# A mixture of experts that sends half of its tokens through sorted blocks

### What does this kernel compute?

```python
def _L3_ffn_ref(input, Wg, W1, b1, W2, b2):          # E = 8, D = 128, H = 256, TOP_K = 2
    logits = jnp.einsum('bsd,de->bse', input, Wg)
    probs = jax.nn.softmax(logits, axis=-1)
    top_vals, top_idx = jax.lax.top_k(probs, TOP_K)
    top_vals = top_vals / jnp.sum(top_vals, axis=-1, keepdims=True)
    onehot = jax.nn.one_hot(top_idx, E, dtype=input.dtype)
    mask = jnp.sum(onehot, axis=2)
    scores = jnp.sum(onehot * top_vals[..., None], axis=2)
    xm = input[None] * jnp.moveaxis(mask, -1, 0)[..., None]
    h = jax.nn.relu(jnp.einsum('ebsd,edh->ebsh', xm, W1) + b1[:, None, None, :])
    y = jnp.einsum('ebsh,ehd->ebsd', h, W2) + b2[:, None, None, :]
    return jnp.sum(y * jnp.moveaxis(scores, -1, 0)[..., None], axis=0)
...
x = x + 0.5 * _L3_ffn_ref(_layernorm(x, axis=-1), ...)
x = x + _L3_attn_ref(_layernorm(x, axis=-1), ...)    # retention, 16 heads of 8 values
x = x + 0.5 * _L3_ffn_ref(_layernorm(x, axis=-1), ...)
```

### Which lines change?

In the first mixture of layer 3 groups 0 and 1 stay dense (32 units). Groups 2 and 3, 1024 tokens with two choices each, go through 23 blocks of 128 slots, which are worked on between unit 22 and unit 23 of the dense ones. VectorE works out each token's two slots; GpSimd scatters the normalized rows to them in DRAM with 16 indirect DMAs; SyncE loads the sorted rows back in three parts, fills the ring of weights (w1, w2 and b1 of a block's expert) and stores the blocks' results; GpSimd gathers them by token with 16 indirect DMAs. The results of groups 2 and 3 are added to x, and groups 1 to 3 normalized and turned, inside the projections of retention. The sorted rows in DRAM are zeroed once. The second mixture of layer 3 stays dense.

```diff
-        self.hidden_mm = k.counted("moe_hidden_mm", groups * self.units)
-        self.hidden = k.counted("moe_hidden", groups * self.units)
-        self.y_mm = k.counted("moe_y_mm", groups * self.units)
-        self.y_used = k.counted("moe_y_used", groups * NE)
+        self.hidden_mm = k.counted("moe_hidden_mm", groups * self.units + blocks)
+        self.hidden = k.counted("moe_hidden", groups * self.units + 2 * blocks)
+        self.y_mm = k.counted("moe_y_mm", groups * self.units + blocks)
+        self.y_used = k.counted("moe_y_used", groups * NE + blocks)
+        self.sorted = None
+        if cut is not None:
+            self.up_mm, self.halves, self.down_mm, self.y_out = (
+                Signal(v.sem, v.start + at) for v, at in ((self.hidden_mm, cut), (self.hidden, cut), (self.y_mm, cut),
+                                                         (self.y_used, cut // nf)))
+            self.hidden_mm, self.hidden, self.y_mm, self.y_used = (
+                Split(v.sem, v.start, at, extra) for v, at, extra in (
+                    (self.hidden_mm, cut, blocks), (self.hidden, cut, 2 * blocks), (self.y_mm, cut, blocks),
+                    (self.y_used, cut // nf, blocks)))
+            self.sorted = Sorted(k, w, first)
...
+        if n == s.cut:
+            sorted_tensor(pe, k, s, s.sorted)
+            hidden(n)
+        if n + 1 < s.groups * S and n + 1 != s.cut:
             hidden(n + 1)
...
+            if s.sorted is not None and i == s.PREFIX_UNIT:
+                sorted_prefix(pe, k, s.sorted)
...
+            if s.cut is not None and (g * NE + e) * nf == s.cut:
+                sorted_vector(dve, st, k, s, s.sorted)
+            if s.sorted is not None and (g, e) == s.places_at():
+                sorted_places(dve, st, k, s.sorted)
...
+class Sorted:
+    GROUPS = 2
+    T0, TS = GROUPS * GT, NT - GROUPS * GT
+    TOKENS = TS * P
+    CHOICES = 2 * TS
+    BLOCKS = (2 * TOKENS + NE * (P - 1)) // P
+    RING, XRING = 6, 3
+    PACKS = (BLOCKS + GT - 1) // GT
+    CHUNKS = ((0, 1), (1, 3), (3, PACKS))
+    MADE = 5
+    MASKS, EXPERTS, SLOTS = 1, 2, 3
...
+def sorted_sync(sp, k, m, s):
+    w = s.w
+    x_back, y_rows = (v.rearrange("(b p) d -> p b d", p=P) for v in (w.x_sorted, w.y_sorted))
+    if s.first:
+        zero = k.zeros[:, 0:2 * D].bitcast(F32)
+        sp.dma_start(x_back, zero.unsqueeze(1).broadcast_to([P, s.BLOCKS, D])).then_inc(s.cleared.sem, 16)
+    def fill(b):
+        r, filled = b % s.RING, s.filled[b % s.RING]
+        e = sp.value_load(s.experts[0:1, b:b + 1], min_val=0, max_val=NE - 1)
+        if b >= s.RING:
+            sp.wait_ge(m.down_mm.sem, m.down_mm.at(b - s.RING + 1))
+        sp.dma_start(s.ring[:, r, 0:2 * P], w.w1_in[:, bass.ds(e, 1), :].rearrange("p a f -> p (a f)"))\
+            .then_inc(filled.sem, 16)
+        sp.dma_start(s.ring[:, r, 2 * P:], w.w2_in[:, bass.ds(e, 1), :, :].rearrange("p a f d -> p (a f d)"))\
+            .then_inc(filled.sem, 16)
+        sp.dma_start(s.b1[:, r, :], w.b1_in[:, bass.ds(e, 1), :].rearrange("p a f -> p (a f)"))\
+            .then_inc(filled.sem, 16)
+    def store(c):
+        blocks = slice(c * GT, c * GT + s.pack(c))
+        sp.wait_ge(m.y_out.sem, m.y_out.at(blocks.stop))
+        sp.dma_start(y_rows[:, blocks, :], s.yb[:, blocks, :]).then_inc(s.stored.sem, 16)
+    sp.wait_ge(s.listed.sem, s.listed.at(s.EXPERTS))
+    for b in range(s.RING):
+        fill(b)
+    sp.wait_ge(s.scattered.sem, s.scattered.at(16 * s.CHOICES))
+    for (c0, c1), come in zip(s.CHUNKS, s.x_back):
+        blocks = slice(c0 * GT, min(c1 * GT, s.BLOCKS))
+        sp.dma_start(s.xg[:, blocks, :], x_back[:, blocks, :]).then_inc(come.sem, 16)
+    for b in range(s.RING, s.BLOCKS):
+        fill(b)
+        if (b - s.RING) % GT == GT - 1:
+            store((b - s.RING) // GT)
+    for c in range((s.BLOCKS - s.RING) // GT, s.PACKS):
+        store(c)
+def sorted_pool(pool, k, m, s):
+    pool.wait_ge(m.norm.rows.sem, m.norm.rows.at(1))
+    if m.mixed is not None:
+        pool.wait_ge(*m.mixed)
+    pool.memset(s.below, 1.0).then_inc(s.made.sem, 1)
+    pool.memset(s.ones, 1.0).then_inc(s.made.sem, 1)
+    pool.wait_ge(s.made.sem, s.made.at(2))
+    pool.affine_select(out=s.below, in_=s.below, compare_op=ALU.is_ge, fill=0.0, base=-1, pattern=[[1, P]],
+                       channel_multiplier=-1).then_inc(s.made.sem, 1)
+    pool.iota(s.numbers, pattern=[[1, s.BLOCKS]], base=0, channel_multiplier=0, allow_small_or_imprecise_dtypes=True)\
+        .then_inc(s.made.sem, 1)
+    pool.iota(s.steps, pattern=[[P, s.TS]], base=0, channel_multiplier=0, allow_small_or_imprecise_dtypes=True)\
+        .then_inc(s.made.sem, 1)
+    def place(c, t):
+        return bass.IndirectOffsetOnAxis(ap=s.slot_i[:, c * s.TS + t:c * s.TS + t + 1], axis=0)
+    if s.first:
+        pool.wait_ge(s.cleared.sem, s.cleared.at(16))
+    pool.wait_ge(m.norm.rows.sem, m.norm.rows.at(NG))
+    pool.wait_ge(s.listed.sem, s.listed.at(s.SLOTS))
+    for t in range(s.TS):
+        for c in range(2):
+            pool.indirect_dma_start(s.w.x_sorted, place(c, t), k.xn[:, s.T0 + t, :], None)\
+                .then_inc(s.scattered.sem, 16)
+    pool.wait_ge(s.stored.sem, s.stored.at(16 * s.PACKS))
+    for t in range(s.TS):
+        for c in range(2):
+            pool.indirect_dma_start(s.y_rows[:, c, t, :], None, s.w.y_sorted, place(c, t))\
+                .then_inc(s.y_in[t // GT].sem, 16)
...
+def sorted_places(dve, st, k, s):
+    n, TS = s.BLOCKS, s.TS
+    dve.wait_ge(s.listing.sem, s.listing.at(1))
+    before = k.ps[:, 7, 0:(TS + 1) * NE].rearrange("p (t e) -> p t e", e=NE)
+    a, b = s.pads[:, 0, :], s.pads[:, 1, :]
...
+    dve.tensor_scalar(s.experts, s.count, float(NE - 1), None, ALU.min).then_inc(s.listed.sem, 1)
+    st.done(dve.tensor_reduce(s.slot, s.prod.rearrange("p c t e -> p (c t) e"), AX.X, ALU.add))
+    dve.tensor_copy(s.slot_i, s.slot).then_inc(s.listed.sem, 1)
+    st.done(dve.tensor_tensor(s.prod, s.sel, k.comb[:, s.T0:, :].unsqueeze(1).broadcast_to([P, 2, TS, NE]), ALU.mult))
+    st.done(dve.tensor_reduce(s.gates, s.prod.rearrange("p c t e -> p (c t) e"), AX.X, ALU.add))
...
+def sorted_tensor(pe, k, m, s):
+    def rows_in(c):
+        chunk = next(i for i, (c0, c1) in enumerate(s.CHUNKS) if c < c1)
+        pe.wait_ge(s.x_back[chunk].sem, s.x_back[chunk].at(16))
+        if c >= 2:
+            pe.wait_ge(s.xT_out.sem, s.xT_out.at(c - 1))
+        for j in range(s.pack(c)):
+            ins = pe.transpose(k.ps[:, 6 + c % 2, j * P:(j + 1) * P], s.xg[:, c * GT + j, :], k.ident[:, :])
+        ins.then_inc(s.xT_ps.sem, 1)
+    def up(b):
+        filled, ring = s.filled[b % s.RING], s.ring[:, b % s.RING, :]
+        pe.wait_ge(s.xT_out.sem, s.xT_out.at(b // GT + 1))
+        pe.wait_ge(filled.sem, filled.at(48 * (b // s.RING + 1)))
+        if b < 2:
+            pe.wait_ge(m.hidden.sem, m.hidden.at(m.cut - 1 + b))
+        else:
+            pe.wait_ge(m.halves.sem, m.halves.at(2 * (b - 1)))
+        at = b % (s.XRING * GT) * P
+        for f in range(2):
+            ins = pe.matmul(k.ps[:, b % 2, f * P:(f + 1) * P], ring[:, f * P:(f + 1) * P], s.xT[:, at:at + P],
+                            start=True, stop=True)
+        ins.then_inc(m.up_mm.sem, 1)
+    def down(b):
+        if b < 4:
+            pe.wait_ge(m.y_used.sem, m.y_used.at(m.cut // m.nf - 3 + b))
+        else:
+            pe.wait_ge(m.y_out.sem, m.y_out.at(b - 3))
+        for f in range(2):
+            pe.wait_ge(m.halves.sem, m.halves.at(2 * b + f + 1))
+            ins = pe.matmul(k.ps[:, 2 + b % 4, 0:D], m.w.h[:, b % 2, f * P:(f + 1) * P],
+                            s.ring[:, b % s.RING, (2 + f) * P:(3 + f) * P], start=(f == 0), stop=(f == 1))
+        ins.then_inc(m.down_mm.sem, 1)
+    pe.wait_ge(s.listed.sem, s.listed.at(s.SLOTS))
+    rows_in(0)
+    rows_in(1)
+    up(0)
+    for b in range(s.BLOCKS):
+        if b + 1 < s.BLOCKS:
+            up(b + 1)
+        if b % GT == 1 and b // GT + 2 < s.PACKS:
+            rows_in(b // GT + 2)
+        down(b)
+    pe.wait_ge(m.halves.sem, m.halves.at(2 * s.BLOCKS))
+    pe.wait_ge(m.y_out.sem, m.y_out.at(s.BLOCKS))
+def sorted_scalar(act, k, m, s):
+    for b in range(s.BLOCKS):
+        act.wait_ge(m.up_mm.sem, m.up_mm.at(b + 1))
+        if b < 2:
+            act.wait_ge(m.y_mm.sem, m.y_mm.at(m.cut - 1 + b))
+        else:
+            act.wait_ge(m.down_mm.sem, m.down_mm.at(b - 1))
+        for f in range(2):
+            at = slice(f * P, (f + 1) * P)
+            act.activation(m.w.h[:, b % 2, at], k.ps[:, b % 2, at], m.func, bias=s.b1[:, b % s.RING, f:f + 1])\
+                .then_inc(m.halves.sem, 1)
+    act.wait_ge(m.down_mm.sem, m.down_mm.at(s.BLOCKS))
+def sorted_vector(dve, st, k, m, s):
+    def turned(c):
+        at = slice(c % s.XRING * GW, c % s.XRING * GW + s.pack(c) * P)
+        dve.wait_ge(s.xT_ps.sem, s.xT_ps.at(c + 1))
+        if c >= s.XRING:
```

(167 more changed lines are left out.)

### Where does the old version spend its time?

One profiled execution on the slowest core, in us unless ns is written; L12 is line 12 of the kernel. 1 busy time (PEld: TensorE's weight loads), 2 busy tenths in 40 slices (PEclk: granted clock), 3 DMA queues, 4 the chain that ended last, 5 costly groups with the idle time before them and its releaser, 6 DMA issues.

```text
span 2115.9 us, 38587 instructions
## 1 busy us (share of the span) xinstructions
PE 1973.3 (93%) x13048; PEld 1236.0 (58%) x13048; DVE 1468.8 (69%) x4158; ACT 1013.1 (48%) x1898; POOL 266.8 (13%) x412
## 2 busy tenths in 40 slices
PE   7999999998999789999999999998997899998898
PEld 3523333333678656666666665788674577775576
DVE  6689999994656557676767676465657655878876
ACT  4347777675334445555555554345434333332233
POOL 2252112120017300000000000074000000000000
PEclk9989999999999899999999999999999999999999
DMA  6210000000026400000000000256200000000000
GB/s 239 29 67 29 23 26 25 23 23 24 16 68 202 148 1 2 1 0 0 0 0 0 0 1 1 76 142 201 79 1 1 1 1 1 1 1 2 1 1 20
DMA packets 62910, 78.06 MB, mean 37 GB/s; under 512 B 18954, under 2 KB 36637, under 8 KB 62016
## 3 DMA queue, kind: packets, MB, share of 16 engines
q1 hardware_dynamic: 57536, 67.18, 10.0%
q0 software_dynamic: 4672, 8.99, 1.8%
q10 hardware_dynamic: 576, 0.26, 0.1%
HBM read 64.14 MB, written 10.88 MB: 35 GB/s over the span
## 4 chain that ended last, share of the span: by engine, by line
PE 83%; DVE 7%; ACT 4%; issue 3%; DMA 1%; SPq 1%; ACTq 0%; POOL 0%; DVEq 0%; POOLq 0%
PE ps L456 13%; PE ps L434 12%; PE ps L1042 7%; PE ps L1076 6%; PE ps L2770 6%; PE ps L2733 6%; PE ps L2754 5%; PE ps L1059 4%; PE ps L839 3%; PE ps L851 3%; PE ps L1026 2%; PE ps L1088 2%; ACT arena L1233 1%; PE ps L1048 1%; PE ps L373 1%
## 5 line engine op out<-in xcount | busy, mean ns | idle before, releaser
L456 PEld LDWEIGHTS ps<-l_w,arena 128*128 128x128 f32 x2560 | 335.7, 192 | 162.2 <-issue 144.7
L3020 DVE TENSOR_REDUCE arena<-ps 128x1 f32<-128x512 f32 x512 | 325.9, 685 | 37.7 <-PE ps L2733 37.7
L456 PE MATMUL ps<-l_w,arena 128*128 128x128 f32 x2560 | 339.4, 276 | 6.4 <-ACT arena L507 4.9
L434 PE MATMUL ps<-xnT,l_w 128*128 128x512 f32 x640 | 332.3, 602 | 3.0 <-ACT xnT L265 3.0
L2925 ACT ACTIVATE arena<-ps 128x1024 f32<-128x1024 f32 x256 | 252.6, 1023 | 100.0 <-PE ps L2754 99.3
L1322 DVE TENSOR_REDUCE arena<-ps 128x1 f32<-128x128 f32 (+7 forms) x256 | 178.7, 750 | 159.9 <-PE ps L1048 159.9
L589 DVE SCALAR_TENSOR_TENSOR x<-ps,comb,x 128x128 f32<-128x128 f32 x576 | 162.2, 344 | 151.6 <-PE ps L456 149.7
L507 ACT ACTIVATE arena<-ps,l_b 128x512 f32<-128x512 f32 x192 | 131.8, 687 | 218.2 <-PE ps L434 217.8
L1241 ACT ACTIVATE arena<-ps 128x512 f32<-128x512 f32 (+1 forms) x192 | 85.5, 489 | 231.6 <-PE ps L1059 231.6
L1233 ACT ACTIVATE arena<-ps,arena 128x128 f32<-128x128 f32 (+7 forms) x256 | 187.2, 746 | 18.8 <-DVE arena L1322 18.8
L2733 PE MATMUL ps<-arena 72*128 72x512 bf16 x512 | 183.5, 387 | 1.8 <-DVE arena L3020 1.1
(11 more groups left out here) (444 smaller groups left out, 2652.3 us busy)
## 6 DMA issues: line engine op xcount, KB each, us to landing
arena<-in_l_w SPq DMA_DIRECT2D x124, 256.0 KB
l_w<-in_l_w SPq DMA_DIRECT2D x2, 2048.0 KB, 14.1
l_w<-in_l_w SPq DMA_DIRECT2D x4, 1024.0 KB, 12.4
arena<-s_parts_q SPq DMA_DIRECT2D x28, 144.0 KB
arena<-s_parts_k SPq DMA_DIRECT2D x28, 144.0 KB
arena<-l_y_rows SPq DMA_DIRECT2D x12, 256.0 KB
s_parts_q<-arena SPq DMA_DIRECT2D x6, 256.0 KB, 3.3
s_parts_k<-arena SPq DMA_DIRECT2D x2, 768.0 KB, 4.7
```

The lines of the kernel that those rows point to most:

```text
L434: pe.matmul(k.ps[:, n % 2, :], w.w1[:, e, f * P:(f + 1) * P], k.xnT[:, g * GW:(g + 1) * GW], start=True, stop=True).then_inc(s.hidden_mm.s ...
L456: ins = pe.matmul(k.ps[:, 2 + e % 4, j * P:(j + 1) * P], w.h[:, n % 2, j * P:(j + 1) * P], w.w2[:, e, f, :], start=(f == 0 and j == 0), st ...
L3020: dve.tensor_reduce(s.nm2[:, place, qt, half:half + 1], k.ps[:, bank, :], AX.X, ALU.max, negate=True)\
```

### How long did it take before?

| | |
|---|---|
| median of three runs | 2117.54 us (2115.57 to 2117.7) |
| the profiled execution's own time | 2117.6 us |
| its span | 2115.9 us |
| TensorE busy | 1973.3 us, 93% |
| VectorE busy | 1468.8 us, 69% |
| ScalarE busy | 1013.1 us, 48% |
| GpSimd busy | 266.8 us, 13% |
| TensorE in the chain that ended last | 83% |
| first mixture of layer 3 | about 1787 to 1900 us |
| projections of retention | about 1901 to 1922 us |

### What happened to the run time?

Run time stayed within half a per cent, up by 0.47%.

The changed kernel takes 2126.57 us (median of 8 runs, 2122.32 to 2131.41), the kernel before 2116.54 us (median of 8, 2113.89 to 2119.45). The ratio is 1.0047 with an interval of 1.0033 to 1.0061: the change costs about 10 us, and the time lies 1.6 us above the forecast range.

The account below looks back on a forecast made before the run. TensorE was taken to bound the dense mixture, VectorE the blocks and retention. The mixture gains 56 - 31 - 10.5, about 14.5 us; projections lose about 11.5; so 2117.5 - 3 = 2114.5 us, between 2102 and 2125.

Parts of the forecast that it names:

- The path removed: First mixture of layer 3: dropping the 32 dense units of groups 2 and 3 takes 56 us off TensorE's path.
- 31 us for the 23 blocks: Sorted blocks in layer 3's first mixture: VectorE sets the pace, about 1.35 us a step with its wait, 31 us.
- strongest way to the slower side: Three fills per block, or the scatter, arrive late: blocks take 1.7 us each, 8 us more, 2123 us; slower overall 0.25.
- The scatter and its wait: Before the blocks: slots 2.7 us, sixteen transfers at 1.27 us; TensorE waits, with transposes and refilling, about 7 us.
- holding up and resuming the dense units: Dense units around the blocks: work on slots holds TensorE up by 1.5 us, resuming costs 2 us.
- Retention: Retention's projections lengthen by about 11.5 us, as VectorE takes on norms of groups 1 and 2 and two joins.
- four terms of 3.3 us less 2: VectorE in retention: two norms and two joins, 3.3 us each, 13 us, less some 2 us it waits today.
- The gathers: After the blocks: 20 us of gathers hide behind ten dense units and the first projections.

### Why was the prediction wrong?

The forecast was 2114.5 us, a gain of 3; measured were 2126.6 us, a loss of 10. The main cause is that SyncE can't issue the weights of the sorted blocks fast enough: three DMAs for each block cost it 2.09 us, the 23 blocks took 45.1 us, and with the same bytes in one DMA a block they took 30.7 us and the kernel 2111.5 us instead of 2126.6.

- **The path removed, 56 us.** Right: 32 dense units of 1.75 us left TensorE's path, and the units that remain still run at that pace.
- **The step that failed: 31 us for the 23 blocks; they took 45.1.** The prediction compared TensorE (about 1.05 us a block) and VectorE (1.35 us) and let the slower one set the pace. The third candidate, the engine that issues the fills, got no row and no term. It stood in the trace of before: layer 1's sorted blocks are filled by the same three instructions, and there, too, SyncE needs 2.09 us from fill to fill. In its timeline of the kernel before (L684 w1, L686 w2, L688 b1):

```profile
1414.78 0.34 SPq L684 DMA_DIRECT2D arena<-in_l_w  x1
1415.21 0.38 SPq L686 DMA_DIRECT2D arena<-in_l_w  x1
1415.77 0.33 SPq L688 DMA_DIRECT2D arena<-in_l_b  x1
1416.87 0.34 SPq L684 DMA_DIRECT2D arena<-in_l_w  x1
```

  Layer 1's blocks have eight products each, which hold TensorE for 1.8 us, so 2.09 us costs them little: between 1405 and 1448 us their first layers stood still for 1.5 us in all. Blocks with half of that work meet the same price per fill. The first six blocks find their weights loaded, for the ring holds six. From the first of the 17 refills to the last are 16 steps of 2.09 us and four stores at 0.5 us, 35.4 us, near the 36.6 us in the trace (1832.61 to 1869.19). The forecast's strongest way to the slower side did name late fills, or a late scatter, but gave no reason for them and 8 us: 1.7 us a block, where 1.96 were measured. It was the issuing and not the bytes: with half of the bytes and of the packets in as many DMAs the kernel took 2134.2 us, for each issue had grown longer, a fill cost 2.52 us, and the blocks 54.3 us.
- **The size of that error explains the whole miss.** The blocks took 45.1 - 31 = 14 us more than forecast, and the forecast was 12 us too low. With one DMA a block and the same bytes the blocks took 30.7 us, as VectorE's pace had said, and the kernel took 2111.5 us, 3 below the forecast. The errors of the other steps are small and nearly cancel.
- **The scatter and its wait.** Right within 2 us: the slots took VectorE 2.8 us, the 16 indirect DMAs 20.3 us (1802.26 to 1822.56), and TensorE waited and turned the first rows from 1820.7 to 1829.6, 8.9 us, where 7 had been put down. For holding up and resuming the dense units 1.5 and 2 us had been put down. That was too much: the two dense stretches took 32.95 + 19.91 = 52.86 us, only 0.6 more than the 108.24 us of before less 56.
- **Retention.** Right: 11.5 us more was forecast (its four terms of 3.3 us less 2 make 11.2), 12.1 measured. Moving the two norms alone, with every unit dense, made the projections 5.5 us and the kernel 6.2 us longer (2122.3 us). The rest, 6.6 us, agrees with two joins of 3.2 us each in the trace (eight updates from 1902.52 and their statistics, to 1905.72); it wasn't run by itself, and with one DMA a block the same projections took 31.4 us, 10.2 more than before, so it is known to 2 us at best. No join waited for its gather: the first began the moment VectorE had evicted its four products.
- **The gathers.** Right but for one microsecond: they ran from 1878.93 to 1898.78 behind the dense units, and nothing waited for their rows. But the last step of group 1's norm, which VectorE did while GpSimd was at the last gather and a MEMSET behind it, took 2.31 us (from 1897.89). With the norms alone moved, and no gather, it took 1.12. Why was not tried.

That the issuing engine can be the limit is also what the Trainium skill says (Perfetto Trace Analysis, "What 'DMA-bound' means"): a kernel can be bound by the sequencer that issues its DMAs, which shows as a track full of DMA slices. The trace agrees, with one addition: the slices fill only 1.05 of each 2.09 us, and the rest is register work between them, so the track looks half empty and is full all the same. Another sentence of the skill (DMA: Bandwidth & Descriptors, "Issuing engines are not separate DMA queues") calls the time that a sequencer needs to initiate a DMA "usually small relative to the DMA itself". Here it was not small: with one instruction a block, 257 KB went every 1.35 us, and issuing them in three, register work included, took 2.09 us.

### What carries over to other kernels?

When a change puts a DMA inside a short loop, give the issuing engine a row in the sum as well: count its instructions per turn, measure from one turn's first issue to the next one's, and compare that with the fastest compute engine, not with the share of time in which the queue looks busy. Halving the work of a loop halves nothing on the engine that feeds it. And a norm that is hidden in a mixture bound by TensorE is paid for once it moves to a stage in which VectorE's work is the chain: two of them cost 0.9 us in the mixture and 5.5 us in the projections.

### What did the runs show of the hardware?

- The time to issue a DMA from SyncE did not follow its bytes: the 1 KB of biases took 0.33 us, 128 KB of weights 0.34 or 0.38 us (once 0.81), 257 KB in one DMA 0.34 us. It rose when the target had 64 partitions instead of 128, to 0.47 us and to 0.48 to 0.54 us. Why was not tried.
- Over the blocks the DMAs moved 195 GB/s with one instruction of 257 KB per block, and 133 GB/s with three for the same bytes.
- TensorE's granted clock was lower where TensorE waited more. It was 0.94 of 2.4 GHz over the blocks with one DMA a block, 0.84 with three and 0.75 with the slower issues. In the changed kernel the four instructions of a first layer took 0.68 us after the wait of 2.71 us that ended at 1845.83, and those of the next block 1.20 us instead of 0.61: from 1847.46 to 1849.50 us the granted clock was 0.50, the 1.2 GHz level:

```profile
1846.78 0.68 PE L1192 MATMUL ps<-arena 128*128 128x128 f32 x4
1847.46 1.20 PE L1181 MATMUL ps<-arena 128*128 128x128 f32 x4
1848.45 1.06 PE L1192 MATMUL ps<-arena 128*128 128x128 f32 x4
```
